# Rotation of queries and keys: three VectorE products per bank made one, the swap of halves moved to GpSimd

### What is the reference?

```python
def rotate_half(x):
    x1, x2 = jnp.split(x, 2, axis=-1)
    return jnp.concatenate([-x2, x1], axis=-1)
...
cos, sin = (jnp.cos(freqs), jnp.sin(freqs))
q = q * cos * scale + rotate_half(q) * sin * scale
k = k * cos / scale + rotate_half(k) * sin / scale
...
qkv = h @ wqkv
q, k, v = jnp.split(qkv, 3, axis=-1)
...
q = l2norm(q) * qs
k = l2norm(k) * ksc
q, k = rotary_xpos(q, k)
o = local_attention(q, k, v)
```

### What was edited?

One VectorE operation per bank now reads the bank twice (a broadcast) and writes its products with the cosine and sine tables, neither swapped. GpSimd adds the sine products with halves swapped, in two additions of 32-element runs. The tables' sign and scale are laid out to match. The arena places are the same. The orders of all engines, the fillers and the lent banks are new.

```diff
-    x = np.stack([..., np.sin(fr) * sc * sign, np.sin(fr) / sc * sign], 1)
+    x = np.stack([..., -np.sin(fr) * sc * sign, -np.sin(fr) / sc * sign], 1)
...
+        self.qk_parts = part(5120, 4096).rearrange("p (c k j h n) -> p c k j h n", c=2, k=2, j=2, h=H)
...
             def rotated(l, k, js):
                 tab = xtab[:, l, k, :].rearrange("p (c j n) -> p c j n", c=2, j=2)
-                half = DH // 2
                 for j in js:
                     ...
-                    x = bank[2 * k + j]
-                    x, x0, x1 = (t.rearrange("p (h n) -> p h n", h=H) for t in (
-                        x, m.own[k][:, 512 * j:512 * j + 512], m.turned[k][:, 512 * j:512 * j + 512]))
-                    dve.tensor_tensor(x0, x, bc(tab[:, 0, j, :], 1, H), ALU.mult)
-                    dve.tensor_tensor(x1[:, :, 0:half], x[:, :, half:], bc(tab[:, 1, j, 0:half], 1, H), ALU.mult)
-                    dve.tensor_tensor(x1[:, :, half:], x[:, :, 0:half], bc(tab[:, 1, j, half:], 1, H), ALU.mult)\
+                    x = bank[2 * k + j].rearrange("p (h n) -> p h n", h=H)
+                    dve.tensor_tensor(m.qk_parts[:, :, k, j, :, :], bc(x, 1, 2), bc(tab[:, :, j, :], 2, H), ALU.mult)\
                        .then_inc(*one("qk_parts"))
...
             def added(l, k):
                 for j in range(2):
-                    own, turned = m.own[k][:, 512 * j:512 * j + 512], m.turned[k][:, 512 * j:512 * j + 512]
+                    own, turned = (m.qk_parts[:, c, k, j, :, :] for c in range(2))
+                    half = DH // 2
                     yield
                     pool.wait_ge(*at("qk_parts", 4 * l + 2 * k + j + 1))
-                    ins = pool.tensor_tensor(own, own, turned, ALU.add)
+                    pool.tensor_tensor(own[:, :, 0:half], own[:, :, 0:half], turned[:, :, half:], ALU.add)
+                    ins = pool.tensor_tensor(own[:, :, half:], own[:, :, half:], turned[:, :, 0:half], ALU.add)
...
 STEPS_IN_TURN = {...}   # pe, act, dve, pool, sp: all new
 BUSY = [...]            # new
 LENT = ...              # new
```

More of the change, by code:

```diff
@@ L74, in shape_constants @@
     sign = np.concatenate([-np.ones(DH // 2), np.ones(DH // 2)])
-    x = np.stack([np.cos(fr) * sc, np.cos(fr) / sc, np.sin(fr) * sc * sign, np.sin(fr) / sc * sign], 1)
+    x = np.stack([np.cos(fr) * sc, np.cos(fr) / sc, -np.sin(fr) * sc * sign, -np.sin(fr) / sc * sign], 1)
     c["xpos"] = x.reshape(2, P, 4 * DH).transpose(1, 0, 2).astype(f)
@@ L97 @@
 STEPS_IN_TURN = {
[L98 to L145, removed]
-}
[L147 to L152, removed]
@@ L153 @@
-LENT = ("3307675151203721437723673237616724313031016230122165344567370174065704362302156776423472734163473507310257733201"
-        "32063201137402520163274653046330")
+    "pe": ("0411041103120111031103110111041109120211081101110212021202110112011605110613011201120414061101120111031301130316"
+            "0216021203150214071105140c110711021204110111021203140712021401180212011a0211021202140113011202130119031102110412"
+            "09120311081306140811011303110513021321140217011b0215011501140111011503140113011102130311011101120113011303110113"
+            "0112011102120112021102120211031102211121012112211122022103270211241122120121012101211102210122011101112103210211"
+            "0411011102110111031103110121032101210222031121110612231321140112051402112205110312021101220421021502122201132116"
+            "0215011103160112091504140111031103120211031105130111061201110a11031201120116011401110119011901120312011101130212"
+            "01140216021102110111041108120211091305140511031108110511021502140116011201110112041501130111011c0215011301150113"
+            "0213031201140114021101110111021201120111011104120121022311210211032111210111230111231222112211230122022111021201"
+            "1101110321110312031101110212071101120121022201210412220121110121112113011205140116061121011104120321032101230311"
+            "0123110211210221122101152113031903140112091403110112021105130b130311011101110711081502180218011i0215041201120311"
+            "0113021401130112051109130b130514071301110a1101130211011401190316011501160411011402160111021701120111011101120112"
+            "0317011101110111011202110113021101120111021202110121110222122202112503112301281102112101130221021121011103110723"
+            "1101211102110111052111021221022103240311221321150312021203150113061521120412051301221222110421011602211102210316"
+            "0211031204110111021105120114051102130611091102130d1303130213011c0117011b05140113011b0114031102120d11081102110214"
+            "09120411011104110412031202140118031c0117011305150111011101160113031201130211011601110112021102130212011102120111"
+            "0111031121122311271124122412221121132o"),
@@ new lines @@
+    "act": ("110a110713031101110911011103120118011202130112011101110212021101110112041101110111051106110113091402110211021503"
+            "1301120211011102150312031301130512071102140617011301150211011502130111051804110311031305110411031203120113011108"
+            "1701130214011301130118011303120112021201110113041301110113011801110b11011201110312032111031101120121011302211122"
+            "1303110721022102230523011402210221120123120121011201110215011301150211011201110112012205110421132311051301120511"
+            "0722022101110512021321160211031101110211011404130113021202110115031303110313011104150112011101110111011802110112"
+            "01110113011102170311031103110111051308120211011101140411021203110213031a0111011103120211011201120111011402120112"
+            "021f021101130311021201110h21022313051105110711012213211321012111240213021102211521130212031a03120113011421022204"
+            "132112210511211302110f1121022112022202210313012102142114011206170513041401110311031503110712011301110112021f0217"
+            "031301110111011201130111091205130612021101120113081301140113021301130216021101110111011103150112011201110311011h"
+            "05130e1402120411012101120111012213210411011123051103110522011124021302110112210111021121011201221221180211021101"
+            "1602110311230112031321120222021101120511011101130211011106220111011221021302130321021104110111011102110314051201"
+            "1201130113041206120111021303120114021501110114011101150113021101170313021101110112051101110411011101110412021203"
+            "1102110112021203130111021601140111021303130111011101110112011101110213041g0312051102110b132112211122112312221121"
+            "16221121142f"),
@@ new lines @@
+    "dve": ("011101110z0p1202110313021104110211021401150212021301130113011802190212061301110113021403120313011106130613011102"
+            "1101110212021501120114031501130512011102160411091101110111081106140111031801120113021301110217011301140515011101"
+            "1303110411011105110214071101110613051102140113031301110111011201140117011601160113011403211202130111210311051403"
+            "1205130312021h06260222012401210521071104210221012102210e11021102220121012111032212220322032702210121012302110221"
+            "01110211021101150111031c0116021521120117210114022112022106210511210116012215011205112202120214031202220112021101"
+            "2111022101110411012114211401150111011401130112021202120211011205110711021104130413011604130111011c01160412011502"
+            "120112071102120512021104110211041121031302110411011202110212011301130311021602160211031c011102150512031102130312"
+            "04110112011h0112021303120127012401210b21062108210121022106220a25042201112312051302110124022212031121011121122111"
+            "0111211701130111021101140114011101150118211421110322041103162102152102130211011304110312011105231121031124012104"
+            "13032101110213221301140118011101130111031202120711091202120111081101140119031k0114011103120213021107110112021105"
+            "110112012106120713041102110212011101160111031702110116011201160313011302140211011205140411011103130212031k011205"
+            "23012201220126012104220a2102210h240a12240213011206210321031103221123012711210212011a0111021a0113021c012112011221"
+            "1102211123061201132101162102120112011102130212011101120313021221031223120312211501132101110211022201120715061101"
+            "12021102110a12011201110b1301140113011403160114011a01110111031101140113011101110311051402110312091101211205130511"
+            "01140212011102120211011301120111011a0113011201120213021101140211011305120312031201120111051j01120111042n11211122"
+            "142v"),
@@ new lines @@
+    "pool": ("011107110711011d02110g11011g04110a210314011d01110212011104210221021102210326012119011423112302220111210a21041801"
+            "1905110c15011c031506210121042203261401192201231101220111012204210a1g01120h1h02110214220a21012104261b211201221223"
+            "01210g22190118210h15011d03142k"),
+    "sp": ("2105120111031602110121061821031101210312021601211104210112031623"),
+}
+BUSY = [("00e8f00000000000000000000000000000000000000005005000005050000305000000000000000000000000000000000000000000000000"
```

(10 more changed lines are left out.)

### What does the profiler show before the change?

One profiled execution on the slowest core, in us unless ns is written; L12 is line 12 of the kernel. 1 busy time (PEld: TensorE's weight loads), 2 busy tenths in 40 slices (PEclk: granted clock), 3 DMA queues, 4 the chain that ended last, 5 costly groups with the idle time before them and its releaser, 6 DMA issues. The chain is left out here.

```text
span 1310.2 us, 29302 instructions
## 1 busy us (share of the span) xinstructions
PE 1137.5 (87%) x11062; PEld 796.9 (61%) x11062; DVE 894.0 (68%) x2930; ACT 875.5 (67%) x2275; POOL 364.3 (28%) x580
## 2 busy tenths in 40 slices
PE   7788888868999788887999988988899989888797
PEld 5456555645867555555676755565577765556576
DVE  2975787573885867675668676766477787776644
ACT  3445787637876668855867587874676677885583
POOL 0430234110641423210423132331054133331013
PEclk9899999999999999999999999999999999999999
DMA  9131000000120000000102100000011200000000
GB/s 322 50 89 24 2 1 1 2 1 5 58 80 13 21 7 1 1 1 5 50 15 82 24 7 1 1 1 2 5 54 34 72 12 3 5 1 1 1 1 9
DMA packets 31933, 34.79 MB, mean 27 GB/s; under 512 B 19185, under 2 KB 23857, under 8 KB 31281
## 3 DMA queue, kind: packets, MB, share of 16 engines
q1 hardware_dynamic: 31792, 32.92, 8.5%
HBM read 25.46 MB, written 7.44 MB: 25 GB/s over the span
## 5 line engine op out<-in xcount | busy, mean ns | idle before, releaser
L1283 ACT ACTIVATE arena<-ps 128x512 f32<-128x512 f32 (+7 forms) x576 | 255.7, 470 | 161.2 <-PE ps L1159 26.1
L2266 POOL TENSOR_TENSOR arena<-arena 128x512 f32<-128x512 f32 x64 | 82.2, 1295 | 243.4 <-DVE arena L1753 242.0
L1542 ACT ACTIVATE arena<-arena,small 128x128 f32<-128x128 f32 (+1 forms) x256 | 129.7, 509 | 1.9 <-DVE small L2018 1.6
L1728 DVE CUSTOM_DVE_ANT_0 arena<-ps,mask_w_bf 128x128 f32<-128x128 f32 (+1 forms) x256 | 67.6, 320 | 50.1 <-PE ps L763 49.9
L2081 DVE TENSOR_REDUCE small<-ps 128x4 f32<-128x1024 f32 x64 | 75.5, 1219 | 31.9 <-PE ps L1140 31.6
L2354 POOL TENSOR_TENSOR late<-late 128x256 f32<-128x256 f32 x32 | 24.6, 770 | 233.3 <-ACT late L1665 233.3
L1595 ACT ACTIVATE arena<-ps 128x512 f32<-128x512 f32 x128 | 66.6, 606 | 29.1 <-PE ps L1179 28.8
L702 PE MATMUL ps<-packed,arena 128*128 128x128 f32 x384 | 61.1, 282 | 21.9 <-DVE arena L1723 9.4
L1942 DVE TENSOR_TENSOR gath<-ps,rank_tab 96x512 f32<-96x512 f32 x96 | 62.6, 678 | 16.1 <-PE ps L639 9.1
L1245 PE MATMUL ps<-w_experts,late 128*128 128x128 f32 x544 | 68.9, 278 | 4.3 <-DVE late L2191 3.2
L1245 PEld LDWEIGHTS ps<-w_experts,late 128*128 128x128 f32 x544 | 65.3, 192 | 10.4 <-DVE late L2191 5.1
(11 more groups left out here) (298 smaller groups left out, 2935.0 us busy)
## 6 DMA issues: line engine op xcount, KB each, us to landing
idxb<-idx_scratch SPq DMA_DIRECT2D x24, 512.0 KB, 5.0
score_scratch<-arena SPq DMA_DIRECT2D x96, 64.0 KB, 1.7
w_experts<-in_experts SPq DMA_DIRECT2D x3, 1088.0 KB, 15.1
w_wqkv<-in_wqkv SPq DMA_DIRECT2D x1, 1536.0 KB, 8.4
arena<-score_scratch SPq DMA_DIRECT2D x96, 16.0 KB, 2.1
arena<-in_x SPq DMA_DIRECT2D x8, 128.0 KB, 2.2
out_x<-late SPq DMA_DIRECT2D x8, 128.0 KB, 1.9
packed<-in_packed SPq DMA_DIRECT2D x2, 431.0 KB, 4.0
```

The costliest lines, as they stand in the source:

```text
L1283: return act.activation(dst, src, ACT.Copy)
L1542: ins = act.activation(probs, probs, ACT.Exp, bias=nb[s][:, i, h:h + 1], scale=cqs[s][:, T, hh_:hh_ + 1], accum_out=ls[s][:, i, h:h + 1])
L1728: ins = dve.tensor_tensor_reduce(masked[:, h, 0:n], bank[h % 2][:, n * (h // 2):n * (h // 2) + n], mask, 1.0, least(h), ALU.add, ALU.max, ...
L2266: ins = pool.tensor_tensor(own, own, turned, ALU.add)
```

### How fast was the old version?

| what | value |
|---|---|
| time, median of 3 runs | 1319.67 us (1318.16 to 1321.11) |
| profiled execution: its own time | 1311.96 us |
| profiled execution: span of the trace | 1310.2 us |
| TensorE (PE) busy | 1137.5 us, 87% |
| VectorE (DVE) busy | 894.0 us, 68% |
| ScalarE (ACT) busy | 875.5 us, 67% |
| GpSimd (POOL) busy | 364.3 us, 28% |
| mean granted TensorE clock | 0.993 of full speed |

### Faster or slower?

New time over old: 0.9883, so faster.

| kernel | time, median | ratio to before, 95% interval |
|---|---|---|
| before | 1320.39 us (1318.16 to 1321.65, 4 runs) | 1 |
| changed | 1306.49 us (1301.08 to 1307.94, 4 runs) | 0.9883 (0.9844 to 0.9923) |

The account below looks back on a forecast made before the run. TensorE, busy 87% of the span, was taken as the bound. The operations counted within about 3 us either way and the new order 5 to 8 us of unknown sign; a slight lean to faster gave 1316 us, range 1303 to 1330.

Parts of the forecast that it names:

- the likeliest case: The whole kernel's forecast time: 1316 us, within a range of 1303 to 1330 us.
- The side: The whole kernel: chances 0.45 faster by over 0.2%, 0.25 within 0.2%, 0.30 slower by over 0.2%.
- VectorE's gain: The rotation's products on VectorE: a bank takes about 1.14 us instead of 1.24, 6 us less over 64 banks.
- GpSimd's cost: The rotation's addition on GpSimd: 1,295 ns becomes two of 770 ns, 0.25 us more a bank, 16 us over 64.
- the feared way to a slower kernel: GpSimd's additions delay keys 0.3 to 0.5 us in most of 32 turns; TensorE's gaps fill no better; near 1328 us.
- what the operations themselves do to the end is within about 3 us either way: The rotation's new VectorE and GpSimd operations, through their chain to TensorE, move the kernel's end by about 3 us at most.
- the rotation's own chain: Chain of two banks: VectorE done 0.2 us sooner, GpSimd's last addition 0.25 us longer, or 0.5 us if held up.
- the larger part: New merge order on every engine, with PSUM loans: moves TensorE's 170 us idle time by 5 to 8 us, sign unknown.

### Why was the prediction right, and where its steps were not?

The main cause of the measured 13.9 us (1320.4 to 1306.5 us): GpSimd's addition cut in two, together with the new order of steps. With the new order and the old operations the kernel took 1317.3 us; with the addition split in that order, and VectorE's three products kept, 1307.4 us; with the whole change 1306.5 us. The split in the old order took 1319.9 us, so it counts only with the new order. The merged VectorE product, from which the change has its name, adds nothing that can be measured beside the split. Without the split, in the new order, the merged product took 1311.9 us, so it may do part of the same work; its interval overlaps that of the new order alone (0.9916 to 0.9960 against 0.9938 to 1.0000).

**The sides and the range were right.** The prediction said faster, 1316 us, between 1303 and 1330 us; the kernel took 1306.5 us, 10 us below the likeliest case. The side was a slight lean (a chance of 0.45), as the prediction itself said that its rows can't tell the sign, and what made most of the gain stood in no term of it: in so far it was luck.

**VectorE's gain was right in size.** It was put at 0.1 us a bank, 6 us in all; two starts 1.14 us apart instead of 1.24 us show the 0.1 us, and busy time fell by 6.7 us. With the old order and both new operations the kernel took 1315.6 us against 1320.4 us, and with the split alone in that order 1319.9 us; the 4 us between them would be the shorter product's, but the intervals overlap.

**GpSimd's cost was put too high.** It was put at 0.25 us a bank, from two additions of 770 ns each. The halves follow each other at 0.7 us, and GpSimd's busy time grew by 11.8 us and not by 16. TensorE's waits for the scaled keys, the feared way to a slower kernel, were 4.7 us before and 4.1 and 4.7 us in two executions of the changed kernel.

**The step that failed: "what the operations themselves do to the end is within about 3 us either way".** In the new order they were worth 10.8 us (1317.3 to 1306.5 us; 9.1 us by a second set of runs, 1308.2 us). The sum followed only the rotation's own chain, from bank to key. It left out what GpSimd's addition does to VectorE's other work: a normalisation that reads only SBUF took 1.49 us instead of 0.42 us when it started beside a 128x512 addition, and 0.95 us beside one of 128x256. TensorE's transposes of the probabilities wait for those normalisations, but that the split pays there is not shown: with the addition split in the new order these waits fell only from 19.8 to 19.0 us. The row was in the trace of the kernel before, next to the ones that were read: an addition from 132.99 for 1.64 us and a normalisation from 133.43 for 1.49 us.

**The merge order as "the larger part", worth 5 to 8 us, was half right.** The order without the operations brought 3.1 us, which its interval hardly tells from nothing (0.9938 to 1.0000). With the new operations in place it brought 9 us (1315.6 to 1306.5 us). Order and operations are worth more together than apart, 13.9 us against 3.1 and 4.8, and the prediction added them up as separate terms.

What stays open: through which waits the split pays, and why it pays in the new order and not in the old. The normalisations beside the additions got shorter in both (their mean went from 531 to 485 ns in the new order, from 504 to 452 ns in the old). VectorE's whole busy time, though, fell only in the new order: from 897.5 to 892.4 us there, and from 894.0 to 894.5 us in the old, where other VectorE instructions took up again what the normalisations gave back. TensorE's idle time goes the same way: with the split it fell from 163.6 to 157.7 us in the new order, spread over many waits of which none changed by more than some 2 us, and from 172.7 to 171.2 us in the old. So the traces of the new order show about 5 to 6 us for the split.

About 4 of the 10 us between the medians go with the granted clock. Its mean was 0.987 in the six runs with the split and 0.982 in the ten without; among 59 runs of the kernel before, 0.01 less of it goes with 8 us more time, so this difference is worth 4 us as an estimate. Whether the split raised the clock or chance did is not shown. The fillers' share, at most some 4 us, is open too.

### What carries over to other kernels?

Before an operation on GpSimd is made longer or shorter, look in the timeline at what VectorE runs beside it: a product of two SBUF operands that ends just behind the GpSimd instruction beside it, and lasts far longer than its fellows, is held, and the shorter the GpSimd instruction, the shorter the hold (1.49 us beside 512 columns, 0.95 us beside 256). Cutting that instruction in two can be worth more than shortening VectorE's own work, and it cost GpSimd 0.14 us a cut; but here it was worth 10 us in one order of steps and nothing in another, so it has to be measured in the order that will be used. When a change brings new operations and a new order, run each with the other's old counterpart before crediting either; here no part alone showed the gain. And before a few us between two sets of runs are credited to an edit, compare the granted clocks of the sets.

### What was not expected of the hardware?

The hold works both ways. With the old operations in the new order, a GpSimd addition that started while VectorE was at a 128x512 normalisation took 1.64 us instead of 1.27 us, and then held the next normalisation for 1.07 us. Even a tiny instruction is held. In the kernel before, L1762, on 16 elements a partition and 0.22 us long by the median of its 32 instances, lasted 1.08 us beside two additions (from 514.71, 2.50 us together) and ended 0.03 us after them, as its timeline shows:

```profile
516.16 1.08 DVE L1762 TENSOR_SCALAR small<-small 128x16 f32<-128x16 f32 x1
```

The same program also varies with TensorE's granted clock. Two profiled executions of the changed kernel had spans of 1306.1 us at a mean clock of 0.981 and 1303.5 us at 0.986; TensorE was busy 1152.0 and 1146.5 us. This is the scatter in which a gain of 3 us is not seen in a few runs.
